# Row loads split by tile, a zero fill moved to another engine, and one warm-up matmul removed

### Which function is being tuned?

```python
x = x + attention(layernorm(x), Wq, Wk, Wv, Wo)      # 16 heads, causal, softmax
x = x + ffn(layernorm(x), w_gate, w_up, w_down)
# ffn: fp4_linear(silu(fp4_linear(x, w_gate)) * fp4_linear(x, w_up), w_down)
# fp4_linear rounds both operands to FP4 in blocks of 16, scaled by the block's largest value
```

### What was edited?

- The rows are loaded in three transfers that match `GROUPS`: tile 0 on SyncE's queue first, tile 1 on ScalarE's queue, tiles 2 and 3 on SyncE's queue behind `wa`. Each has a semaphore of its own, on which `ST` waits.
- The zeros of `stacks[0]` are written by an ACTIVATE on ScalarE after that of `vaug`, instead of a memset on VectorE.
- The step `D.3.1` (one matmul of 512 columns, after the first reciprocal deviation) is taken out of TensorE's list.

```diff
-        "D.0.8:4 C.1.1:01 C.1.0:23 D.2.1:4 D.3.1:4 XNT.0:4 D.1.2:5 XNT.1:5 PK.0:4 ...
+        "D.0.8:4 C.1.1:01 C.1.0:23 D.2.1:4 XNT.0:4 D.1.2:5 XNT.1:5 PK.0:4 ...
...
-        x_loaded = [sem(f"x_loaded{f}") for f in range(HALVES)]
+        x_loaded = [sem(f"x_loaded{f}") for f in range(len(GROUPS))]
...
+        def load_rows(queue, f):
+            first, end = GROUPS[f][0], GROUPS[f][-1] + 1
+            rows = x[first * P:end * P].rearrange("(t p) d -> p t d", p=P)
+            queue.dma_start(xs[:, first:end, :], rows).then_inc(x_loaded[f], 16)
...
-            sp.dma_start(xs[:, 0:HT_TILES, :], rows_of(0)).then_inc(x_loaded[0], 16)
+            load_rows(sp, 0)
             sp.dma_start(wa[:, :, :], w_attn).then_inc(wa_loaded, 16)
+            load_rows(sp, 2)
             sp.dma_start(wstack[:, :, :], w_stack).then_inc(wstack_loaded, 16)
...
-            act.dma_start(xs[:, HT_TILES:NT, :], rows_of(1)).then_inc(x_loaded[1], 16)
+            load_rows(act, 1)
...
             drain(wide, zero[:, :].to_broadcast(list(wide.shape))).then_inc(vaug_zeroed, 1)
+            wide = stacks[0][:, :, :].bitcast(F32).rearrange("p c n -> p (c n)")
+            drain(wide, zero[:, :].to_broadcast(list(wide.shape))).then_inc(stack_filled, 1)
...
-            nc.vector.memset(stacks[0][:, :, :].bitcast(I32), 0).then_inc(stack_filled, 1)
...
-                    if new(x_loaded[GROUPS[f][0] // HT_TILES], 16):
-                        dve.wait_ge(x_loaded[GROUPS[f][0] // HT_TILES], 16)
+                    if new(x_loaded[f], 16):
+                        dve.wait_ge(x_loaded[f], 16)
```

More of the change, by code:

```diff
@@ L516, in quantise_step @@
                 quantise(eng, what, apart, apart, on_scalar(side, *at), True, False, *(x_args if side == "x" else h_args)(at[0])).then_inc(chain[at[0]], 1)
-        def rows_of(f):
-            return x[HS * f:HS * (f + 1)].rearrange("(t p) d -> p t d", p=P)
+        def load_rows(queue, f):
+            first, end = GROUPS[f][0], GROUPS[f][-1] + 1
+            rows = x[first * P:end * P].rearrange("(t p) d -> p t d", p=P)
+            queue.dma_start(xs[:, first:end, :], rows).then_inc(x_loaded[f], 16)
         @block.sync
         def _(sp):
-            sp.dma_start(xs[:, 0:HT_TILES, :], rows_of(0)).then_inc(x_loaded[0], 16)
+            load_rows(sp, 0)
             sp.dma_start(wa[:, :, :], w_attn).then_inc(wa_loaded, 16)
+            load_rows(sp, 2)
             sp.dma_start(wstack[:, :, :], w_stack).then_inc(wstack_loaded, 16)
@@ L1103, in _ @@
                     claim(pe, new, name, i)
-                    if new(x_loaded[i // HT_TILES], 16):
-                        pe.wait_ge(x_loaded[i // HT_TILES], 16)
+                    if new(x_loaded[min(i, len(GROUPS) - 1)], 16):
+                        pe.wait_ge(x_loaded[min(i, len(GROUPS) - 1)], 16)
                     nc.tensor.matmul(bank_of("OY", i)[:, 0:D], ident[:, :], xs[:, i, :], start=True, stop=False)
```

### What did one profiled run look like?

How to read it: one execution, slowest core, us unless ns; L and a number is a source line. 1 busy time by engine, 2 the same in 40 slices (tenths; PEclk the granted TensorE clock), 3 DMA queues, 4 the chain that set the end, 5 groups by cost and what they waited for, 6 DMA issues and landing times.

```text
span 73.3 us, 2318 instructions; the slowest of 8 cores (71.8 to 73.3 us)
## 1 busy us (share of the span) xinstructions
PE 67.0 (91%) x895; PEld 48.2 (66%) x895; DVE 55.1 (75%) x146; ACT 49.8 (68%) x128; POOL 48.3 (66%) x104
## 2 busy tenths in 40 slices
PE   3999999999995999999999999999999888989770
PEld 1355867768862966677666785677986576768760
DVE  4783959589492999999978979996960995699400
ACT  2942728976885497889888989998983634325530
POOL 6659398689926994799994398637859952950000
PEclk9999999999999999999999999999999999999999
DMA  0888100541542000000000000000000000100102
GB/s 0 196 176 253 55 0 0 149 120 30 154 131 77 9 4 1 2 9 1 1 0 1 9 1 0 10 0 1 0 9 0 0 0 0 45 0 0 36 0 72
DMA packets 3674, 2.84 MB, mean 39 GB/s; under 512 B 464, under 2 KB 3536, under 8 KB 3664
## 3 DMA queue, kind: packets, MB, share of 16 engines
q1 hardware_dynamic: 3392, 2.57, 13.3%
q10 hardware_dynamic: 272, 0.13, 0.7%
HBM read 1.25 MB, written 0.26 MB: 21 GB/s over the span
## 4 chain that ended last, share of the span: by engine, by line
PE 69%; DVE 7%; ACT 7%; SPq 5%; DMA 3%; issue 2%; POOL 2%
PE bank L1068 14%; PE bank L1123 7%; PE bank L916 6%; PE bank L1005 6%; SPq L534 5%; PE bank L1050 5%; PE bank L979 4%; DMA qstack<-qparts 3%; PE bank L1037 3%; PE bank L1095 2%; ACT qs L671 2%; PE bank L1167 2%; PE bank L1106 2%; POOL kparts L622 2%; PE bank L1023 2%
## 5 line engine op out<-in xcount | busy, mean ns | idle before, releaser
L713 ACT ACTIVATE pt<-bank 128x512 f32<-128x512 f32 (+1 forms) x44 | 22.4, 559 | 3.7 <-PE bank L1037 2.9
L838 DVE TENSOR_REDUCE maxs<-bank 128x1 f32<-128x384 f32 (+1 forms) x32 | 18.3, 612 | 1.5 <-PE bank L1005 1.3
L628 POOL TENSOR_SCALAR_AFFINE_SELECT pt<-pt 128x512 f32<-128x512 f32 x16 | 10.0, 638 | 4.7 <-ACT pt L713 4.7
L1068 PE MATMUL bank<-pt,vaug 128*32 128x128 f32 x320 | 11.0, 276 | 0.0
L916 PE MATMUL bank<-warm 128*128 128x128 bf16 (+1 forms) x66 | 9.2, 284 | 1.2 <-DVE warm L771 1.2
L838 DVE TENSOR_REDUCE tokq<-bank 128x2 f32<-128x512 f32 (+1 forms) x12 | 7.5, 686 | 2.7 <-PE bank L994 2.7
L1068 PEld LDWEIGHTS bank<-pt,vaug 128*32 128x32 f32 x320 | 8.1, 109 | 1.6 <-issue 0.4
L916 PEld LDWEIGHTS bank<-warm 128*128 128x128 bf16 x66 | 5.3, 107 | 3.6 <-issue 2.0
L979 PE MATMUL bank<-maskb,identb 128*128 128x128 bf16 (+2 forms) x44 | 7.3, 258 | 0.1
L1037 PE MATMUL bank<-qe,ks 32*128 32x128 f32 x96 | 6.0, 281 | 0.0
L1005 PE MATMUL bank<-kstack,qstack 64*128 64x384 bf16 (+1 forms) x32 | 5.3, 357 | 0.7 <-DMA qstack<-qparts 0.7
(11 more groups left out here) (159 smaller groups left out, 153.2 us busy)
## 6 DMA issues: line engine op xcount, KB each, us to landing
kstack<-kparts SPq DMA_DIRECT2D x6, 128.0 KB, 2.4
wraw<-w_ffn SPq DMA_DIRECT2D x3, 192.0 KB, 5.5
qstack<-qparts SPq DMA_DIRECT2D x6, 64.0 KB, 2.3
wa<-w_attn SPq DMA_DIRECT2D x1, 256.0 KB, 3.6
out<-x_binade SPq DMA_DIRECT2D x4, 64.0 KB, 1.5
xs<-x ACTq DMA_DIRECT2D x1, 128.0 KB, 3.4
xs<-x SPq DMA_DIRECT2D x1, 128.0 KB, 3.0
wstack<-w_stack SPq DMA_DIRECT2D x1, 128.0 KB, 4.9
```

What stands on the lines that cost most here:

```text
L628: nc.gpsimd.affine_select(out=w, in_=w, compare_op=ALU.is_ge, fill=0.0, base=0, pattern=[[0, A], [1, P]], channel_multiplier=-1).then_inc( ...
L713: nc.scalar.activation(pt_of(i)[:, ss[0]:ss[-1] + 1, a, 0:w], scores_of("E", i, u)[:, 0:len(ss) * w].rearrange("p (s n) -> p s n", s=len(ss)),
L838: nc.vector.tensor_reduce(maxima(i, a, ss) if i < FIRST else maxs[:, i - FIRST, ss[0], a:a + 1], v, AX, ALU.max, negate=True).then_inc(s_r ...
L1068: last = nc.tensor.matmul(pv_bank(i)[VW * a:VW * (a + 1), tile(s // PAIR)], vaug[:, j, A * s + a, :], pt_of(i)[:, s, a, tile(j)], start=(n ...
```

### How fast was the old version?

| What | Before |
|---|---|
| Time, median of 3 runs | 74.57 us (74.56 to 75.02) |
| The profiled execution's own time | 75.05 us |
| Its span on the slowest core | 73.3 us |
| Spans of the 8 cores | 71.8 to 73.3 us |
| TensorE busy | 67.0 us (91%) |
| VectorE busy | 55.1 us (75%) |
| ScalarE busy | 49.8 us (68%) |
| GpSimd busy | 48.3 us (66%) |
| Chain that ended last, by engine | PE 69%, DVE 7%, ACT 7%, SyncE's queue 5%, DMA 3% |
| Loads of `xs`, issue to landing | 3.0 us (SyncE's queue), 3.4 us (ScalarE's queue), 128 KB each |

### Faster or slower?

Run time went up by 2.4%.

The kernel became slower: 76.76 us median against 74.72 us for the kernel before in the same comparison, a ratio of 1.0241 with a 95% interval of 1.0191 to 1.0291. The profiled execution took 76.69 us, and its slowest core spans 75.0 us instead of 73.3.

The account below looks back on a forecast made before the run. The prediction took TensorE's own queue of zero matmuls to set the pace up to the first transposition, then tiles 2 and 3 once D.3.1 was gone. Its sum was 74.57 - 0.27 = 74.3 us, range 73.8 to 75.0 us.

Parts of the forecast that it names:

- TensorE's zero matmuls set the first transposition before the change, and the removed one was worth about 0.3 us: TensorE's queue before the first transposition: removing D.3.1 takes out 0.43 us; with the data's wait, transposition 0.3 us earlier.
- Tiles 2 and 3 would land at about 5.0 us: Row loads behind the attention weights: landing at about 5.0 us, when the same 512 KB, rows and weights, had come.
- the 6.24 us predicted: TensorE's first transposition: near 6.24 us, after statistics (0.76 us), normalisation (0.32 us) and about 0.16 us until TensorE takes it.
- The wait would be paid back by the matmul saved, with nothing else changed: From first transposition to kernel end: despite the wait for tiles 2 and 3, most of 0.3 us gained reaches the end.
- The slower rival: Tiles 2 and 3 land only at about 6.0 us, first transposition 7.24, end about 75.3; slower by over 1%: 0.12.
- ScalarE's added fill costs nothing: ScalarE before 6.79 us: the added fill, about 0.95 us, falls into its idle time and costs nothing.

### Why was the prediction wrong?

The main cause of the outcome: the rows of tiles 2 and 3 land later than before, VectorE's fixed order makes the first normalisation wait for them, TensorE then stands idle for up to 1.9 us, and on some cores it runs the projections behind that at half clock. Changing only the loads made the kernel slower by 2.4% (ratio 1.0243), as much as the whole change (1.0241). Putting only the first two normalisations ahead of the late statistics brought the changed kernel back to 1.0031.

- **TensorE's zero matmuls set the first transposition before the change, and the removed one was worth about 0.3 us: right.** With that matmul alone removed the kernel took 74.71 us, 0.35% less (0.9965, 0.9937 to 0.9994), which is about 0.26 us.
- **Tiles 2 and 3 would land at about 5.0 us: wrong, the step that failed first.** Their statistics started between 5.44 and 6.35 us on the eight cores, and the rows landed at 6.24 us on the slowest, whose first transposition came at 7.32 us instead of the 6.24 us predicted. The estimate let these rows land when the first 512 KB had landed before the change, with the attention weights, and it went wrong twice. It took the weights' landing from one core, 3.6 us from issue; in the same execution the eight cores show 2.9 to 4.6 us, half of them 4.4 us or more, and the metric is the slowest core. And the same bytes did not land in the same time: over the eight cores the rows landed at about 5.9 us on average, the weights before at about 5.25 us. The prediction saw that VectorE's order would make this wait count, and put too small a number on it.
- **The wait would be paid back by the matmul saved, with nothing else changed: wrong, a term was missing.** No term stood for TensorE's clock. The slowest core ran at granted clock 0.5 from 8 to about 11.4 us, behind 1.89 us with no matmul. With five zero matmuls put into that stretch the rows stayed as late, no core lost its clock, and the kernel took 75.66 us (ratio 1.0100, 1.0061 to 1.0139): lateness costs about 1.0%, the clock about 1.4%.
- **The slower rival, landing at 6.0 us and ending at 75.3 us: the right mechanism, its time too low.** It carried the lateness alone, 1.0% of 74.57 us. The kernel with the late rows and full clock lost as much (75.66 us, ratio 1.0100); the 76.76 us measured holds the clock as well.
- **ScalarE's added fill costs nothing: right, as far as the runs can tell.** The load change without it loses as much as the whole change (1.0243 and 1.0241, each known to about half a per cent).

What stays open is why these rows take some 4 us and more to land. Waiting for the weights is not enough of a reason: on core 6 of the changed kernel the weights had landed by 3.9 us, and the rows only at 5.8 us. Putting the rows second on ScalarE's queue instead, behind tile 1, did not help (79.90 us, ratio 1.0466, 1.0352 to 1.0581). In the execution profiled there the weights too took up to 5.5 us, so it does not say whether the place behind the weights matters.

### What carries over to other kernels?

When a load is split so that its first part comes sooner, look at what each engine's list puts behind the last part: work that needs only the first part has to stand ahead of the wait for the last, or the split makes things worse. Read a landing time from all cores and take the late ones, since the slowest core sets the time. And where a change opens an idle stretch on TensorE, price the clock behind it, not only the stretch.

### What did the runs show of the hardware that was not expected?

TensorE's granted clock fell to 0.5 behind idle stretches of only 1.5 to 1.9 us (1.47 us on core 3 and 1.89 us on core 7 of the changed kernel, 1.50 us on core 0 with the warm-up matmul put back), and stayed there for about 3 us although matmuls ran back to back. The length of the stretch does not decide it: core 4 with the matmul put back kept full clock behind 1.72 us, and core 6 with the rows on ScalarE's queue ran its first transposition behind 2.10 us at full clock (0.33 us). Nor was it the same core in every execution: cores 3 and 7 show a mean granted clock of 0.977 in the profiled execution of the changed kernel, cores 1, 2, 5 and 6 in another, cores 0, 2 and 7 in a third. The Trainium skill ("TensorE: Matmul & The Clock Gate", Part 1) says that the point at which a busy TensorE gets its full clock varies from run to run; the trace agrees across cores: the four causal masks, which follow the same eight zero matmuls, took 0.60 us on cores 5 and 7 of the changed kernel, 0.83 us on core 3 and 1.06 us on the other five.
